# Zero rows written by ScalarE, transfers of the maxima issued by SyncE, and new orders, in a two-layer transformer kernel

### What does this kernel compute?

```python
x = x + attn_a(layernorm(x), w_qkv, w_o)
x = x + ffn(layernorm(x), gate_w, base_w, base_b, lora_A, lora_B)
x = x + attn_b(layernorm(x), wq, wk, wv, wo)
x = x + ffn(layernorm(x), gate_w, base_w, base_b, lora_A, lora_B)

def attention(x):                 # rope on q and k
    scores = einsum('bhsd,bhtd->bhst', q, k) * scale
    probs = softmax(where(causal, scores, -inf))
    return (probs @ v) @ w_o
```

### What does the change do?

ScalarE now writes zeros over all 128 rows of each of the four QK stacks (`zeros(gg)`) before the first stack transfers; two transfers from SyncE (512 and 128 KB) that wrote only every fourth row are gone. The transfers `mr` of the maxima's rows are the same, but SyncE issues all 128 of them. The lists of steps are new on SyncE, TensorE, ScalarE, VectorE and GpSimd, with other buffer numbers of T in places.

```diff
@@ SyncE
             def st(p, i):
...
-                w.wait_ge(S["c_kr"], 32)
+                w.wait_ge(S["kz"], gg + 1)
...
-            def zero_rows():
-                w.wait_ge(S["kz"], 1)
-                z = Rh[0:32, :, :].rearrange("r c t -> r (c t)").bitcast(F32)
-                e.dma_start(QK[3:P:4, :, 0:1024].bitcast(F32),
-                            z.unsqueeze(1).to_broadcast([32, 4, 1024])).then_inc(S["c_kr"], 16)
-                e.dma_start(QK[3:P:4, :, 1024:1280].bitcast(F32), Rh[0:32, :, :].bitcast(F32)).then_inc(S["c_kr"], 16)
...
+            def mr(p, i):
+                w.wait_ge(S["ml" if i else "mc"], p + 1)
+                w.wait_ge(S["b"], 6 * p - 18)
+                e.dma_start(QK[3 + 32 * i:68 + 32 * i:64, p % 4, 0:1024].bitcast(F32),
+                            mT[:, p % 2, i, :].bitcast(F32)).then_inc(S[f"md{p % 2}"], 16)
...
-            const("minus"); const("trig"); rows(2); rows(3); zero_rows(); load(4); load(5); load(6); load(7); load(12)
...
+            first(0); first(1); rows(1); const("iden"); load(0); load(1); load(2); load(3); const("trig")
+            const("mask"); load(4); rows(2); rows(3); sw(0, 0); load(5); sw(0, 2); load(6); const("minus"); load(7)
+            load(12); load(13); st(0, 0); st(0, 2); st(0, 1); st(1, 0); st(1, 2); st(2, 2); st(2, 0); st(3, 0)
+            st(1, 1); st(3, 2); st(2, 1); st(3, 1); sw(1, 2); sw(1, 0); load(14); mr(0, 0); mr(0, 1); mr(1, 0)
+            mr(1, 1); load(15); rows(4); load(16); load(8); st(4, 0); mr(2, 0); mr(2, 1); st(4, 1); st(4, 2); xc(0)
...
@@ ScalarE
             def rh(s, b):
...
-                    w.wait_ge(S["c_kr"], 32)
...
-            def mr(p, i):
-                w.wait_ge(S["ml" if i else "mc"], p + 1)
-                w.wait_ge(S["b"], 6 * p - 18)
-                e.dma_start(QK[3 + 32 * i:68 + 32 * i:64, p % 4, 0:1024].bitcast(F32),
-                            mT[:, p % 2, i, :].bitcast(F32)).then_inc(S[f"md{p % 2}"], 16)
...
-            def zeros():
+            def zeros(gg):
                 w.wait_ge(S["vinit"], 1)
-                e.activation(Rh[0:32, :, :].rearrange("r c t -> r (c t)"), V[0:32, :, :, :, :].rearrange(
-                    "r s q g d -> r (s q g d)"), ACT.Copy, scale=0.0).then_inc(S["kz"], 1)
+                e.activation(QK[:, gg, :], V[:, 0, 0, 0, 1:2].to_broadcast([P, 1280]), ACT.Copy,
+                             scale=0.0).then_inc(S["kz"], 1)
...
-            whi(0); norm("a", 0); whi(1); norm("a", 1); high("a", 0, 0); high("a", 1, 1); whi(2); whi(3); zeros()
...
+            norm("a", 0); norm("a", 1); high("a", 0, 0); high("a", 1, 1); whi(0); whi(1); whi(2); whi(3); norm("a", 2)
+            norm("a", 3); whi(4); high("a", 2, 0); qe(0, 0, 3); qe(0, 1, 3); high("a", 3, 1); qe(0, 2, 2)
+            norm("a", 4); zeros(0); zeros(1); ve(0, 2); rh(0, 1); rh(0, 0); rh(0, 2); norm("a", 5); whi(5); zeros(2)
...
```

More of the change, by code:

```diff
@@ L33 @@
 oe0 oe1 xc lc rp rd rr mu oh ol ho om ox ha fA fe fg hb fb fC fx xb mx mi mif gx gn w0 w1 te tw wf lw wt wh ll whi wlv
-wlp vinit half out0 out1 out2 out3 xq0 xq1 nmu nhi nlo xl0 xl1 x0_0 x0_1 x1 x2 x3 x4 c_id c_trig c_kr c_min c_mask c_bias
+wlp vinit half out0 out1 out2 out3 xq0 xq1 nmu nhi nlo xl0 xl1 x0_0 x0_1 x1 x2 x3 x4 c_id c_trig c_min c_mask c_bias
 c_iota wd0 wd1 wd2 wd3 wd4 wd5 wd6 wd7 wl0 wl1 wl2 wl3 wl4 wl5 wl6 wl7 wl8 wl9 wl10 wl11 wl12 wl13 wl14 wl15 wl16"""
@@ L359, in _ @@
[L359 to L363, removed]
@@ new lines, in _ @@
+            st(5, 2); mr(3, 0); mr(3, 1); st(5, 0); rd(0); st(5, 1); rr(0); st(6, 0); st(7, 0); st(6, 1); st(6, 2)
+            st(7, 2); st(7, 1); load(9); sw(2, 0); xc(1); mr(4, 0); mr(4, 1); rd(1); mr(5, 0); mr(5, 1); rr(1)
+            load(10); sw(2, 2); load(11); mr(6, 0); mr(6, 1); const("iota"); const("bias"); mr(7, 0); mr(7, 1)
+            st(8, 0); st(8, 1); st(8, 2); st(9, 2); wd(17); st(9, 0); xc(2); st(10, 2); st(9, 1); st(10, 1); rd(2)
+            st(10, 0); mr(8, 0); mr(8, 1); rr(2); st(11, 2); st(11, 0); sw(3, 0); st(11, 1); xc(3); sw(3, 2); rd(3)
@@ L392, in _ @@
+            store(15)
             for i in range(4):
@@ new lines, in _ @@
+            A(2, 2, 1, ("m", 7)); B(1, 0, 3, ("ex", 2)); A(3, 0, 2, ("m", 8)); B(1, 1, 0, ("ex", 3))
+            B(1, 2, 3, ("ex", 4)); A(3, 1, 1, ("m", 9)); A(3, 2, 0, ("ex", 5)); qkvB(2, 0, 0, 3, ("ex", 6))
+            M2(2, 2, ("m", 10)); qkvB(2, 0, 1, 3); qkvB(2, 0, 2, 3); qkvB(2, 0, 3, 3); PV(0, 1, ("m", 11))
+            qkvB(2, 1, 0, 3); M2(3, 2, ("ml", 3)); B(2, 0, 0, ("m", 12)); qkvB(2, 1, 1, 3); qkvB(2, 1, 2, 3)
+            qkvB(2, 1, 3, 3); B(2, 1, 1, ("oe1", 1)); A(4, 0, 2, ("ml", 4)); qkvA(2, 0, 0, 0, ("ex", 7))
@@ new lines, in _ @@
+            vT(2, 2, ("m", 20)); oM(0, 0, 0, 2, ("ve", 3)); B(4, 0, 0, ("m", 21)); B(4, 1, 1, ("ml", 6))
+            A(7, 0, 3, ("al", 7)); B(4, 2, 0, ("ex", 13)); oM(0, 0, 1, 2); A(7, 1, 1, ("ex", 14))
+            A(7, 2, 0, ("ex", 15)); front("a", 7, 3, ("m", 22)); oM(0, 1, 0, 2); oM(0, 1, 1, 2); B(5, 0, 1, ("m", 23))
+            qkvB(3, 0, 0, 3, ("al", 8)); qkvB(3, 0, 1, 3); qkvB(3, 0, 2, 3); M2(6, 1, ("ex", 16)); qkvB(3, 0, 3, 3)
+            B(5, 1, 0, ("m", 24)); qkvB(3, 1, 0, 3); M2(7, 1, ("ml", 7)); qkvB(3, 1, 1, 3); qkvB(3, 1, 2, 3)
@@ new lines, in _ @@
+            qkvB(3, 1, 3, 3); B(5, 2, 0, ("ex", 17)); oM(0, 1, 2, 2); oM(0, 1, 3, 2); B(6, 0, 1, ("ml", 8))
+            oM(0, 0, 2, 2); oM(0, 0, 3, 2); B(6, 1, 3, ("qe2", 4)); B(6, 2, 0, ("ex", 18)); PV(2, 1, ("ex", 19))
+            A(8, 0, 3, ("ex", 20)); A(8, 1, 2, ("ox", 2)); qkvA(3, 0, 0, 0, ("ex", 21)); B(7, 0, 1, ("oe1", 3))
+            qkvA(3, 0, 1, 0); A(8, 2, 3, ("m", 25)); qkvA(3, 0, 2, 0); B(7, 1, 2, ("m", 26)); qkvA(3, 0, 3, 0)
+            front("f", 0, 1, ("ex", 22)); qkvA(3, 1, 0, 0); A(9, 0, 2, ("ex", 23)); M2(8, 3, ("m", 27))
@@ new lines, in _ @@
+            qkvA(3, 1, 1, 0); qkvA(3, 1, 2, 0); A(9, 1, 3, ("ml", 9)); front("f", 1, 2, ("m", 28))
+            B(7, 2, 1, ("fl", 1)); qkvA(3, 1, 3, 0); A(9, 2, 3, ("m", 29)); B(8, 0, 1, ("ex", 24))
+            fA(0, 0, 0, 2, ("fl", 2)); fA(0, 0, 1, 2); A(10, 0, 0, ("qe1", 4)); fA(0, 1, 0, 2); fA(0, 1, 1, 2)
+            B(8, 1, 1, ("ex", 25)); PV(3, 3, ("m", 30)); A(10, 1, 0, ("m", 31)); B(8, 2, 2, ("fg", 1))
+            fB(0, 0, 0, 1, ("ex", 26)); A(10, 2, 3, ("oe1", 4)); front("a", 8, 0, ("m", 32)); fB(0, 0, 1, 1)
@@ new lines, in _ @@
+            fB(0, 0, 2, 1); fB(0, 0, 3, 1); A(11, 0, 2, ("ex", 27)); M2(9, 3, ("m", 33)); fB(0, 1, 0, 1)
+            fB(0, 1, 1, 1); fB(0, 1, 2, 1); M2(10, 3, ("ml", 10)); A(11, 1, 0, ("al", 9)); fB(0, 1, 3, 1)
+            oM(1, 0, 0, 2, ("m", 34)); fW(0, 3, ("ml", 11)); oM(1, 0, 1, 2); B(9, 0, 0, ("m", 35))
+            B(9, 1, 3, ("ll", 1)); fC(0, 1, 1); B(9, 2, 0, ("ex", 28)); fC(0, 0, 1); oM(1, 1, 0, 2)
+            B(10, 0, 3, ("ex", 29)); A(11, 2, 0, ("ex", 30)); oM(1, 1, 1, 2); front("a", 9, 1, ("fx", 2))
@@ new lines, in _ @@
+            B(10, 1, 3, ("ex", 31)); oM(1, 1, 2, 2); oM(1, 1, 3, 2); B(10, 2, 0, ("m", 36)); M2(11, 1, ("al", 10))
+            oM(1, 0, 2, 2); oM(1, 0, 3, 2); PV(4, 1, ("ml", 12)); qkvA(4, 0, 0, 3, ("ex", 32))
+            A(12, 0, 0, ("ex", 33)); vT(3, 2, ("ox", 4)); A(12, 1, 1, ("oe1", 5)); qkvA(4, 0, 1, 3)
+            B(11, 0, 2, ("ve", 4)); qkvA(4, 0, 2, 3); B(11, 1, 0, ("m", 37)); qkvA(4, 0, 3, 3)
+            A(12, 2, 2, ("ex", 34)); front("f", 2, 1, ("m", 38)); qkvA(4, 1, 0, 3); A(13, 0, 0, ("ex", 35))
@@ new lines, in _ @@
+            B(12, 0, 0, ("ml", 14)); B(12, 1, 1, ("fg", 2)); fB(1, 0, 0, 2, ("oe1", 6)); A(14, 2, 0, ("ex", 37))
+            fB(1, 0, 1, 2); fB(1, 0, 2, 2); fB(1, 0, 3, 2); vT(4, 3, ("m", 44)); A(15, 0, 1, ("ex", 38))
+            M2(14, 0, ("m", 45)); fB(1, 1, 0, 2); front("a", 10, 3, ("ve", 5)); fB(1, 1, 1, 2); fB(1, 1, 2, 2)
+            fW(1, 1, ("m", 46)); B(12, 2, 0, ("ml", 15)); fB(1, 1, 3, 2); A(15, 1, 3, ("al", 11)); fC(1, 1, 2)
+            B(13, 0, 1, ("ll", 2)); B(13, 1, 0, ("ex", 39)); fC(1, 0, 2); oM(2, 0, 0, 3, ("m", 47))
@@ new lines, in _ @@
+            B(13, 2, 1, ("ex", 40)); oM(2, 0, 1, 3); B(14, 0, 0, ("ex", 41)); A(15, 2, 2, ("fx", 4))
+            B(14, 1, 1, ("ex", 42)); oM(2, 1, 0, 3); oM(2, 1, 1, 3); front("a", 11, 0, ("ex", 43)); oM(2, 1, 2, 3)
+            M2(15, 1, ("ex", 44)); B(14, 2, 2, ("m", 48)); oM(2, 1, 3, 3); A(16, 0, 0, ("al", 12))
+            A(16, 1, 1, ("ml", 16)); oM(2, 0, 2, 3); oM(2, 0, 3, 3); A(16, 2, 2, ("ex", 45)); PV(6, 0, ("m", 49))
+            qkvB(5, 0, 0, 1, ("m", 50)); qkvB(5, 0, 1, 1); qkvB(5, 0, 2, 1); qkvB(5, 0, 3, 1); B(15, 0, 3, ("ox", 6))
@@ new lines, in _ @@
+            B(15, 1, 0, ("oe1", 7)); qkvB(5, 1, 0, 1); qkvB(5, 1, 1, 1); qkvB(5, 1, 2, 1); B(15, 2, 2, ("m", 51))
+            qkvB(5, 1, 3, 1); qkvA(5, 0, 0, 3, ("ex", 46)); A(17, 0, 0, ("ex", 47)); qkvA(5, 0, 1, 3)
+            qkvA(5, 0, 2, 3); A(17, 1, 2, ("ex", 48)); qkvA(5, 0, 3, 3); front("f", 4, 1, ("qe2", 6))
```

(124 more changed lines are left out.)

893 lines of the change are left out of this document (360 added, 533 removed).

### What does the profiler show before the change?

One profiled execution on the slowest core, in us unless ns is written; L12 is line 12 of the kernel. 1 busy time (PEld: TensorE's weight loads), 2 busy tenths in 40 slices (PEclk: granted clock), 3 DMA queues, 4 the chain that ended last, 5 costly groups with the idle time before them and its releaser, 6 DMA issues.

```text
span 721.3 us, 20894 instructions
## 1 busy us (share of the span) xinstructions
PE 652.8 (91%) x7488; PEld 495.7 (69%) x7488; DVE 575.9 (80%) x2724; ACT 489.9 (68%) x940; POOL 506.7 (70%) x497
## 2 busy tenths in 40 slices
...
GB/s 244 230 152 51 147 147 108 100 165 69 120 117 145 110 111 141 116 156 90 167 117 131 134 65 194 76 163 83 96 141 125 141 55 143 49 89 81 39 96 60
DMA packets 51015, 85.82 MB, mean 119 GB/s; under 512 B 8352, under 2 KB 25504, under 8 KB 50912
## 3 DMA queue, kind: packets, MB, share of 16 engines
...
## 4 chain that ended last, share of the span: by engine, by line
PE 40%; DVE 16%; POOL 15%; DMA 8%; issue 7%; ACT 7%; SPq 5%; ACTq 1%; POOLq 0%; DVEq 0%
PE T L405 20%; DVE T L1135 9%; PE T L497 8%; DMA QK<-R 4%; PE T L469 4%; PE T L406 3%; PE T L483 3%; POOL PT L1308 3%; DVE nm L1135 2%; POOL OL L230 2%; ACT PT L902 2%; POOL R L194 2%; POOL Qs L200 2%; POOL ND L222 1%; POOL R L207 1%
## 5 line engine op out<-in xcount | busy, mean ns | idle before, releaser
L1135 DVE CUSTOM_DVE_ANT_0 T<-T,mask 128x256 f32<-128x256 f32 (+1 forms) x1024 | 328.1, 390 | 30.5 <-PE T L469 29.7
L902 ACT ACTIVATE PT<-T 128x1024 f32<-128x1024 f32 x192 | 189.1, 1023 | 34.0 <-PE T L483 29.2
L1308 POOL TENSOR_SCALAR_AFFINE_SELECT PT<-PT 128x1024 f32<-128x1024 f32 x128 | 137.8, 1099 | 31.7 <-ACT PT L902 31.7
L1135 DVE DVE_READ_ACCUMULATOR2_ANT nm<- 128x1 f32 x1024 | 141.2, 138 | 0.0
L469 PE MATMUL T<-QK 64*128 64x256 f32 (+1 forms) x1024 | 99.2, 300 | 23.9 <-DMA QK<-R 15.7
L469 PEld LDWEIGHTS T<-QK 64*128 64x128 f32 x1024 | 79.7, 198 | 55.6 <-DMA QK<-R 24.8
L405 PE MATMUL T<-XH,WQh 64*128 64x256 f32 x384 | 113.3, 295 | 3.1 <-DVE XL L1102 2.4
L406 PE MATMUL T<-XH,WQh 64*128 64x256 f32 x384 | 113.4, 295 | 0.0
L405 PE MATMUL T<-XL,WQh 64*128 64x256 f32 x384 | 108.4, 282 | 0.0
L406 PE MATMUL T<-XL,WQh 64*128 64x256 f32 x384 | 108.4, 282 | 0.0
L405 PE MATMUL T<-XH,WQl 64*128 64x256 f32 x384 | 108.4, 282 | 0.0
(11 more groups left out here) (140 smaller groups left out, 2439.3 us busy)
## 6 DMA issues: line engine op xcount, KB each, us to landing
...
```

The costliest lines, as they stand in the source:

```text
L902: e.activation(PT[:, 2 * (k % RING):2 * (k % RING) + 2, :], T[j][:, :, :], ACT.Exp, scale=0.25).then_inc(S["ex"], 1)
L1135: ins = e.tensor_tensor_reduce(t, t, mask[:, 256 - n:256], 1.0, LOWEST, ALU.add, ALU.max, nm[:, p % 2, 0, 8 * a + 2 * g + q:8 * a + 2 * g ...
L1308: e.affine_select(out=blk, in_=blk, compare_op=ALU.is_ge, fill=0.0, base=0, pattern=[[0, 8], [1, 128]], channel_multiplier=-1).then_inc(S[ ...
```

### How long did it take before?

| what | value |
|---|---|
| median of three runs | 725.0 us |
| profiled execution, its own time | 722.99 us |
| its span | 721.3 us |
| TensorE matmul busy | 652.8 us (91%) |
| VectorE busy | 575.9 us (80%) |
| GpSimd busy | 506.7 us (70%) |
| ScalarE busy | 489.9 us (68%) |
| chain that ended last, by engine | PE 40%, DVE 16%, POOL 15%, DMA 8%, issue 7%, ACT 7%, SPq 5%, ACTq 1% |
| ScalarE's exponential, 128x1024 | 1023 ns each, 192 times |
| stack transfers of high parts, SyncE | 64 of 256 KB, 3.7 us from issue to landing |
| mean granted TensorE clock | 0.964 of full speed |

### What was predicted before the run?

TensorE was taken to bound the kernel over most of its length, with VectorE's maxima the chain from 40 to 60 us. 725 - 7 (ScalarE issue) - 3 (start) + 2 (SyncE), new orders zero, gave 717 us, range 703 to 730.

### What happened to the run time?

Faster: a run takes 1.5% less time than it did.

The changed kernel takes 711.3 us (median of 4 runs, 710.4 to 712.6) beside 724.7 us for the kernel before: ratio 0.985, 95% interval 0.981 to 0.989. The profiled execution took 712.64 us, with a span of 710.9 us. 13.4 us are gone, where 8 were forecast. Each later kernel ran beside runs of its own of the kernel before, whose medians lay between 722.4 and 723.8 us, and its ratio is to those; so differences of 2 or 3 us between medians of different kernels are within what two series of the same kernel differ by. A few executions were far slower than the rest (one of the kernel before at 885 us, up to 2175 us for one other kernel); the ratios leave them out and the medians count them, which matters for one kernel alone, that with both parts in the old orders: 724.5 in place of 725.3 us.

What follows compares the result with a forecast made beforehand.

Steps and rivals of the forecast that it cites:

- the term that was put at zero: Step orders changed on four engines; their effect could not be read and was taken as zero.
- The 7 us taken off for ScalarE: Issue of the maxima's transfers on ScalarE directly held 1% of the chain of waits; 7 us taken off.
- ScalarE's load "from 556 to about 495 us": ScalarE's real load, 66 us of issue included, falls from 556 to about 495 us, zero writes included.
- The 3 us at the start: First 120 us: exponentials and splits leave ScalarE earlier, 640 KB of zeros and their 6.6 us wait go; 3 us off.
- The 2 us for SyncE: SyncE's fixed order and shared queue delay the maxima's transfers two to three us, mostly hidden; 2 us added back.
- their landing is mostly hidden: No wait read was ended by the landing of the maxima's rows, so two to three us of delay mostly hide.
- SyncE had room: SyncE waits 164 us in its two longest rows alone, so the added 66 us of issue fits.
- The way to the other side: SyncE's in-order waits hold back stack transfers; TensorE stops 0.8 us more in each of 16 slots, giving 735 us.

Runs made afterwards that it cites:

- both parts in the old orders: The kernel before with SyncE issuing the maxima's transfers and ScalarE writing the zeros, without the new orders: 725.3 us, ratio 1.002.

### Why was the prediction right, and which of its steps were not?

**The main cause.** The 13.4 us come from the new orders and ScalarE's freedom from the transfers together; neither gains much alone. In the old orders, putting the 128 transfers on SyncE gave 725.3 us beside 723.8 us for the kernel before. In the new orders with ScalarE issuing again, the kernel took 721.3 us, only 2.4 us less than the kernel before. Both together took 711.3 us, so the move is worth 10 us in the new orders and nothing in the old. A part of what the orders bring is the start of the pipeline: reordering mainly the first slot of the old kernel brought its first scores from 41.2 to 36.7 us and its time to 719.1 beside 722.8 us. Which of the later orders put ScalarE's time to use is not shown.

**The direction and the time.** 717 us was forecast, in a range of 703 to 730; 711.3 us was measured. The sum was 725 less 7 for issue time on the chain of waits, less 3 at the start, plus 2 for SyncE, with the new orders at zero. That it came within 6 us is partly luck: what it credited to the move and to the zeros brought nothing in the old orders, and the gain hung on the term that was put at zero.

**The 7 us taken off for ScalarE.** With the new orders this term was 10 us, a little more than forecast, and 128 plain ScalarE writes of 318 ns in place of the issues gave 724.2 us, so ScalarE's time alone is enough to explain it. As an effect of the move alone it was zero: even with no such transfers on any engine the old orders took 722.6 us. The profile before held the sign of this: TensorE's matmuls waited 8.7 us of 721 for ScalarE in it, its weight loads 16.5. With the new orders and the issues on ScalarE the two were 28.3 and 37.8 us, and with the issues on SyncE 12.0 and 31.0. Issuing held its 1% of the chain of waits in the old orders all the same, and taking it away there shortened nothing: a share on the chain tells that a step stood there, not that the chain gets shorter without it.

**ScalarE's load "from 556 to about 495 us".** This added all 66 us of issue to the busy time. Instruction and issue together occupied ScalarE for 524.6 us before, since 33 us of 69 us of issue ran under the instruction ahead; after, it was 491.8 us. The freed time was 33 us, half of what was said. The same overlap is a reason why, in the new orders, 128 writes of 572 ns cost 31 us of kernel time, and 128 issues of 518 ns only 10.

**The 3 us at the start.** It was 5.9 us by the transfer of the first softmax sums, and for another reason than the one given. The zero transfers and their 6.6 us wait were worth nothing: sending them again in the changed kernel gave 710.6 us. The queries of the first slot go first now through projection, copy, swap, rope and stack, and TensorE waited 2.78 us in place of 7.11 for the first stack. The step that failed was to take the effect of the new orders as zero; the new lists had the first slot's query copies and swap ahead of the keys', and the chain of waits before ran through just that swap (4.17 us) and stack (3.64 us).

**The 2 us for SyncE.** Leaving the transfers out of the changed kernel gave 706.8 us, so on SyncE they cost some 4 us, about twice the estimate, though the scatter allows less. That their landing is mostly hidden held in the changed kernel, whose matmuls waited 1.3 us for it in all and its weight loads 3.3; but it hangs on their places: put 1.5 us later in the old orders, they made the matmuls wait 11.2 us (and weight loads, overlapping, 14.7), and the kernel took 733.1 us. That SyncE had room was right: its two rows of waits that made up 164 us fell to 119 us.

**The way to the other side.** SyncE's fixed order was to hold stacks back, 0.8 us in each of 16 slots, until 735 us; that is 13 us, and on top of the forecast it gives 730, so the figure was 5 us too high by its own working. In the old orders SyncE did wait 74.5 us for the copies, and the cost was at most a few us (725.3). The dear case was the opposite one, transfers that wait behind others in SyncE's order.

The Trainium skill's page "DMA: Bandwidth & Descriptors", section "Issuing engines are not separate DMA queues", says that transfers started by different engines run on the same 16 DMA engines and that spreading them saves only the time to initiate them. The runs fit it: in the new orders 128 issues on ScalarE cost 0.25 us of kernel time for each us that they occupied it, and 128 plain writes, which send nothing, 0.27. What the page doesn't speak of is the place in the issuing engine's order, and that was worth 7.8 us here (733.1 against 725.3 us).
